# A layer with attention and routed experts: each batch's moments beside the next batch's statistics, half of the routing moved into attention

### What is the reference?

```python
xn = layernorm(x)                                  # x: 8 batches x 1024 tokens x 128
# attention part, on xn
a = layernorm(xn) * g1 + be1
q, k, v = split(a @ qkv_w + qkv_b)                 # 16 heads of 8
kv, z = sum_n (elu(k)+1) v, sum_n (elu(k)+1)       # per batch and head
y = ((elu(q)+1) @ kv) / max((elu(q)+1) @ z, 1e-6)
x1 = xn + y @ out_w + out_b
att = x1 + gelu((layernorm(x1)*g2 + be2) @ w1 + b1) @ w2 + b2
# experts, on xn: 8 experts, 2 for each token
weights, sel = top_k(xn @ gate_w, 2); weights = softmax(weights)
ffn = sum_k weights[k] * (swiglu(xn @ W1[sel] + B1[sel]) @ W2[sel] + B2[sel])
out = x + att + ffn
```

### Which lines change?

Statistics and moments: before, one or two batches were taken together, all statistics first, then a chain of small dependent steps. After, a step of batch b's moments is followed by one statistics instruction of batch b + 1. The inverse for the second normalisation is computed once for all batches.

```diff
+            def moments_of(b):
+                nxt = (lambda t: stat(b + 1, t)) if b + 1 < NBATCH else (lambda t: None)
...
+                v.tensor_tensor(part[:, 2, 0:TPB], sx[1], sx[4], ALU.add).then_inc(s("sums_ready"), 1)
+                nxt(0)
+                dve.wait_ge(s("sums_ready"), b + 1)
...
+                v.tensor_scalar(mv[:, 0, cs], part[:, 2, 0:TPB], 0.5, None, ALU.mult).then_inc(s("mean_ready"), 1)
+                nxt(1)
...
-            norm_batches(2, 3)
+            moments_of(1)
+            apply_batch(0)
+            moments_of(2)
+            fold_cols()
             apply_batch(1)
-            fold_cols()
-            norm_batches(3, 5)
             fold_parts()
-            apply_batch(2)
-            norm_batches(5, 7)
-            for b in (3, 4):
-                apply_batch(b)
-            norm_batches(7, 8)
-            for b in (5, 6, 7):
-                apply_batch(b)
+            for b in range(3, NBATCH):
+                moments_of(b)
+                apply_batch(b - 1)
+            apply_batch(NBATCH - 1)
```

```diff
-            split_weights()
...
-            first_best(0)
-            gate_gap(0)
+            undo_second_norm()
+            split_weight(0)
             for h in range(2):
                 split_a(0, h)
-            slots(0, 0)
-            gate_weights(0)
-            dve.wait_ge(s("gates_ready"), NBATCH)
-            first_best(1)
-            gate_gap(1)
+            best(0, gates[:, ROUTES[0][1], :])
+            count(0)
+            mask_first(0)
+            gate_gap(0)
+            slots(0, 3)
             feature_q(0, 0)
             feature_k(0, 0)
-            slots(1, 7)
+            gate_weights(0)
             feature_q(0, 1)
             feature_k(0, 1)
-            gate_weights(1)
+            dve.wait_ge(s("gates_ready"), NBATCH)
+            best(1, gates[:, ROUTES[1][1], :])
...
                     mask_kv(b + 1)
+                if b == -1:
+                    count(1)
+                    mask_first(1)
...
+            def rest_of_first():
+                split_weight(1)
+                slots(1, 7)
+                gate_gap(1)
```

ScalarE computes the first gate exponential behind `elu_k(0, 0)` and the second behind step -1. TensorE:

```diff
-            rank(0, 0)
             pe.wait_ge(s("gates_ready"), NBATCH - 1)
             project_q(0, 0)
+            project_kv(0, 0)
+            rank(0, 3)
             project_q(0, 1)
...
             pe.wait_ge(s("slots_ready"), 1)
-            project_kv(0, 0)
             project_kv(0, 1)
...
-            rank(1, 7)
+            pe.wait_ge(s("bv_saved"), 1)
+            stay_warm(banks[:, 6, 0:D], 8)
             kv_acc(0)
```

`stay_warm` multiplies the identity with itself, 8 times here and 10 times in step -1 ahead of the transposes; `rank(1, 7)` follows the first `attend`. The feed-forward's bias is no longer a multiplication in each `ff_down`; it is added once to the experts' output bias (a token's two weights sum to 1):

```diff
-                mm(banks[:, bank, :], ones_b[:, 0:P], bias_2[:, :, :].rearrange("p c n -> p (c n)"),
-                   start=True, stop=False)
...
+                v.tensor_tensor(er_raw[0:n3, FE:FE + D], er_raw[0:n3, FE:FE + D], b2_rows[0:n3, :], ALU.add)\
+                    .then_inc(s("er_biased"), 1)
```

Scatters on GpSimd: waits are counted over pairs, and the row numbers and weights of the second 64 blocks are written in two halves, the second of them between blocks 96 and 97 of the sequence. At the experts' start, the first two row tiles are transposed into other banks (4 and 5), and the last second-norm pieces of batch 4 come behind them:

```diff
             for n in range(2):
                 low_x(n)
+            for h in range(2):
+                split_b(MID, h)
+            add_x1(MID)
             for h in range(2):
                 split_a(MID + 2, h)
```

More of the change, by code:

```diff
@@ L98, in layer_kernel @@
         bias_o = sb("bias_o", [P, GT, D], BF16)
-        bias_2 = sb("bias_2", [P, GT, D], BF16)
+        bias_2 = sb("bias_2", [P, 1, D], BF16)
+        b2_rows = sb("b2_rows", [P, D])
         bv_rows = sb("bv_rows", [P, D])
@@ L128, in layer_kernel @@
         first_b = sb("first_b", [P, NE], BF16)
-        reset = [wqkv_raw[:, i * NT * NE // 4:(i + 1) * NT * NE // 4].bitcast(BF16) for i in range(2)]
-        reset.append(sb("reset", [P, NE * NT], BF16)[:, :])
+        reset_all = sb("reset_all", [P, NE * NT], BF16)
         num = sb("num", [P, NE])
@@ L155, in layer_kernel @@
         hh = sb("hh", [P, NF, GT * P])
+        flat_hh = hh[:, :, :].rearrange("p f n -> p (f n)")
+        pick_first = flat_hh[:, 0:NT * NE].rearrange("p (c e) -> p c e", e=NE)
+        reset_half = flat_hh[:, NT * NE:NT * NE + NT * NE // 4].bitcast(BF16)
+        pick_second = w1_raw[:, :].rearrange("p (c e) -> p c e", e=NE)
         ew_ring = sb("ew_ring", [P, RW, H2])
@@ L200, in layer_kernel @@
         ring_in = [s(f"ring_in_{u}") for u in range(RW)]
-        list_dma = [s(f"list_dma_{q}") for q in range(4)]
+        list_dma = [s(f"list_dma_{q}") for q in range(2)]
         back_dma = [s(f"back_dma_{q}") for q in range(4)]
@@ L237, in down_bank, with rows_bank @@
             return 4 if (b, h) == (LAST, 1) else 5
+        def rows_bank(n):
+            return 4 + n if n < 2 else n % 2
         def list_count(q, n):
-            return 16 * ((n - q + 3) // 4)
+            return 16 * (n // 4 * 2 + min(max(n % 4 - 2 * q, 0), 2))
         block = ctx.enter_context(nc.Block())
@@ L294, in load_rows @@
                     sp.wait_ge(s("pad_dma"), 16 * (NE + 1))
-                    for q in range(4):
+                    for q in range(2):
                         sp.wait_ge(list_dma[q], list_count(q, LISTS))
@@ L428, in _, with second_rows @@
                    allow_small_or_imprecise_dtypes=True).then_inc(s("c_first"), 1)
-            g.memset(reset[2], 1.0).then_inc(s("c_reset"), 1)
-            pool.wait_ge(s("c_reset"), 1)
-            g.memset(reset[2].rearrange("p (e c) -> p e c", e=NE)[:, :, 0:1], 0.0).then_inc(s("c_reset"), 1)
+            resets = ((reset_all[:, :], NT), (reset_half, NT // 2))
+            for rows, n in resets:
+                g.memset(rows, 1.0).then_inc(s("c_reset"), 1)
+            pool.wait_ge(s("c_reset"), 2)
+            for rows, n in resets:
+                g.memset(rows.rearrange("p (e c) -> p e c", c=n)[:, :, 0:1], 0.0).then_inc(s("c_reset"), 1)
             for b in range(POOLN):
                 rows_norm(b)
+            g.memset(br_ring[:, :, :], 0.0).then_inc(s("c_ring"), 1)
+            def second_rows(i):
+                cs = ROUTES[i][1]
+                bs = slice(i * NBATCH // 2, (i + 1) * NBATCH // 2)
+                g.iota(ids[:, bs, :], pattern=[[SEQ, NBATCH // 2], [1, TPB]], base=TOKENS + i * NBATCH // 2 * SEQ,
+                       channel_multiplier=TPB).then_inc(s("second_rows"), 1)
+                g.tensor_copy(xn_rows[:, cs, D + 1], top[:, 8, cs]).then_inc(s("second_rows"), 1)
+                pool.wait_ge(s("second_rows"), 2 * i + 2)
             def scatter_rows(n, src, index):
-                free_wait(pool, list_dma[n % 4], 16 * (n // 4))
+                if n % 2 == 0:
+                    free_wait(pool, list_dma[n // 2 % 2], 32 * (n // 4))
                 g.indirect_dma_start(xs, bass.IndirectOffsetOnAxis(ap=index, axis=0), src, None)\
-                    .then_inc(list_dma[n % 4], 16)
+                    .then_inc(list_dma[n // 2 % 2], 16)
             for k in range(2):
@@ L443, in _ @@
                     pool.wait_ge(s("weights_ready"), 4)
[L444 to L450, removed]
                 for c in range(NT):
+                    if k == 1 and c % HALF == 0:
+                        second_rows(c // HALF)
                     if k == 0 and c % HALF == 0:
@@ L512, in bias_rows @@
                 act.wait_ge(s("c_bias"), 4)
-                for dst, c, n in ((bias_k, 0, 2), (bias_v, 1, 1), (bias_o, 2, GT), (bias_2, 3, GT)):
+                for dst, c, n in ((bias_k, 0, 2), (bias_v, 1, 1), (bias_o, 2, GT), (bias_2, 3, 1)):
                     a.activation(dst[0:3, :, :], banks[0:3, 6, c * D:(c + 1) * D].rearrange("p (a d) -> p a d", a=1)
@@ L603, in act_step @@
                     elu_q(b + 2, 1)
-                if att:
+                if att and not split:
                     evac_b(b + 1, 0)
@@ L607, in act_step @@
                     elu_k(b + 2, 1)
-                if att and b + 1 != LAST:
+                if att and b + 1 != LAST and not split:
                     evac_b(b + 1, 1)
@@ L702, in mean_var, with stat @@
                 dve.wait_ge(done, count + 3)
[L704 to L718, removed]
+            def stat(b, t):
+                if t == 0:
+                    dve.wait_ge(x_in[b % 2], 16 * (b // 2) + 16)
+                ins = v.bn_stats(stats[:, b % 2 * TPB + t, :], x_all[:, b * TPB + t, :])
+                if t == TPB - 1:
+                    ins.then_inc(s("st_ready"), 1)
@@ new lines, in moments_of @@
+            def moments_of(b):
+                nxt = (lambda t: stat(b + 1, t)) if b + 1 < NBATCH else (lambda t: None)
+                cs = slice(b * TPB, (b + 1) * TPB)
+                sx = [stats[:, b % 2 * TPB:(b % 2 + 1) * TPB, q] for q in range(6)]
+                dve.wait_ge(s("st_ready"), b + 1)
+                v.tensor_tensor(part[:, 0, 0:TPB], sx[1], sx[4], ALU.subtract)
+                v.tensor_tensor(part[:, 1, 0:TPB], sx[2], sx[5], ALU.add)
+                v.tensor_tensor(part[:, 2, 0:TPB], sx[1], sx[4], ALU.add).then_inc(s("sums_ready"), 1)
+                nxt(0)
+                dve.wait_ge(s("sums_ready"), b + 1)
+                v.scalar_tensor_tensor(part[:, 3, 0:TPB], part[:, 0, 0:TPB], 0.25, part[:, 0, 0:TPB],
```

(128 more changed lines are left out.)

48 lines of the change are left out of this document (17 added, 31 removed).

### What does the profiler show before the change?

How to read it: one execution, slowest core, us unless ns; L and a number is a source line. 1 busy time by engine, 2 the same in 40 slices (tenths; PEclk the granted TensorE clock), 3 DMA queues, 4 the chain that set the end, 5 groups by cost and what they waited for, 6 DMA issues and landing times. The chain is left out here.

```text
span 512.2 us, 11765 instructions
## 1 busy us (share of the span) xinstructions
PE 465.1 (91%) x3592; PEld 425.8 (83%) x3592; DVE 398.1 (78%) x1009; ACT 333.6 (65%) x761; POOL 333.9 (65%) x329
## 2 busy tenths in 40 slices
PE   2689579899899999969999999999999999999985
PEld 2588468778788888959999999999998999887964
DVE  6989687886969886787777777878777777367997
ACT  2587948595756565667767776777777777447232
POOL 8698777777777777707787777877786778500000
PEclk9999799999999999979999999999999999999989
DMA  7500111111141121536768676868687775195234
GB/s 243 161 3 6 49 54 57 51 55 53 44 137 54 52 73 55 157 90 183 233 198 249 191 244 196 254 187 248 206 243 214 206 223 152 30 374 214 84 123 164
DMA packets 47191, 74.42 MB, mean 145 GB/s; under 512 B 9197, under 2 KB 29561, under 8 KB 47130
## 3 DMA queue, kind: packets, MB, share of 16 engines
q1 hardware_dynamic: 38490, 56.62, 36.3%
q0 software_dynamic: 8640, 17.06, 9.7%
HBM read 51.17 MB, written 23.39 MB: 146 GB/s over the span
## 5 line engine op out<-in xcount | busy, mean ns | idle before, releaser
L437 POOL DMA_INDIRECT expert_rows<-xn_rows,slot_u x128 | 127.4, 995 | 40.8 <-issue 38.7
L1474 PE MATMUL banks<-w_ring,hs 128*128 128x128 f32 x568 | 82.9, 282 | 0.5 <-DVE hs L1165 0.5
L1134 DVE TENSOR_TENSOR w_split<-ew_ring,w_split 128x512 fp32r<-128x512 f32 x71 | 49.2, 694 | 40.3 <-ACT w_split L617 40.2
L1474 PEld LDWEIGHTS banks<-w_ring,hs 128*128 128x128 f32 x568 | 75.4, 193 | 1.6 <-DVE hs L1165 0.7
L468 POOL DMA_INDIRECT expert_out<-bb,xg_first x48 | 55.7, 1160 | 31.9 <-ACT bb L658 14.7
L1460 PE MATMUL banks<-xT_p,w_split 128*128 128x256 f32 x426 | 71.6, 297 | 0.0
L1450 PE MATMUL banks<-xT_p,w_split 128*128 128x256 f32 x426 | 69.2, 299 | 2.2 <-DVE xT_p L1152 2.1
L468 POOL DMA_INDIRECT expert_out<-bb,ek x48 | 56.4, 1176 | 16.6 <-issue 12.5
L1326 PE MATMUL banks<-bT_p,w_p 128*128 128x512 f32 x192 | 54.9, 420 | 9.4 <-ACT hh L578 3.2
L468 POOL DMA_INDIRECT expert_out<-bb,x x46 | 52.8, 1147 | 14.1 <-issue 11.6
L1460 PEld LDWEIGHTS banks<-xT_p,w_split 128*128 128x128 f32 x426 | 61.7, 194 | 0.0
(11 more groups left out here) (216 smaller groups left out, 919.3 us busy)
## 6 DMA issues: line engine op xcount, KB each, us to landing
ew_ring<-in_ew SPq DMA_DIRECT2D x71, 256.0 KB
w_ring<-in_ew2g SPq DMA_DIRECT2D x71, 129.0 KB
x_all<-in_src SPq DMA_DIRECT2D x8, 512.0 KB, 4.4
aT_all<-expert_out SPq DMA_DIRECT2D x8, 512.0 KB, 8.3
xn_rows<-expert_out SPq DMA_DIRECT2D x8, 512.0 KB, 9.0
out<-x_all SPq DMA_DIRECT2D x7, 512.0 KB, 2.6
xg_first<-expert_rows SPq DMA_DIRECT2D x24, 132.0 KB
ek<-expert_rows SPq DMA_DIRECT2D x24, 132.0 KB
```

Source lines behind the costliest of these rows:

```text
L437: g.indirect_dma_start(xs, bass.IndirectOffsetOnAxis(ap=index, axis=0), src, None)\
L1134: v.tensor_tensor(w1_split[:, n % RS, 1, :], ew_ring[:, n % RW, :], w1_split[:, n % RS, 0, :], ALU.subtract).then_inc(s("w1_low"), 1)
L1474: mm(banks[:, 6 + n % 2, t * D:(t + 1) * D], hs[:, n % 2, c * MT + t * P:c * MT + (t + 1) * P], w2_ring[:, u, c * D:(c + 1) * D], start=(c ...
```

### What were the times without the change?

| | before |
|---|---|
| median of 3 runs | 514.07 us |
| profiled execution, and its span | 514.62 us, 512.2 us |
| TensorE busy | 465.1 us (91%) |
| VectorE busy | 398.1 us (78%) |
| ScalarE busy | 333.6 us (65%) |
| GpSimd busy | 333.9 us (65%) |

### What was predicted before the run?

The scatters were taken to bound the experts' start at least as much as attention. +0.5 us up to there and about 1.2 us saved behind gave some -0.7 us; with warmer clocks, 513.2 us (510.0 to 516.0).

### Did it help?

Run time went up by 1.3%.

The changed kernel takes 520.44 us (median of 4 runs, 519.48 to 521.6) against 514.08 us (median of 4 runs, 512.91 to 514.75): the ratio is 1.013, with a 95% interval of 1.0105 to 1.0155. It got slower by about 6.4 us.

A forecast was written before the change was run, and what follows sets the result against it.

The forecast's parts named there:

- What the experts wait for: Before the experts: GpSimd's 128 scatters set their start at least as much as the attention, whose gain ends in longer waiting.
- The shorter hand-over at the experts' start: At the experts' start, with an addition moved behind it: returns about 1 us.
- The front: Before the scatters: last transposes some 2.3 us sooner, key/value sums 3 to 4 us sooner, first scatter near 51 us.
- the scatters after the first: GpSimd's scatters up to the experts: rows land about 1.5 us later, after a first scatter at about 51 us.
- a shorter pause between its halves: Between the two halves of the scatters: gives back some 0.3 us.
- The tail: Behind the experts' start: six of the 16 removed bias multiplications, worth about 1.2 us.
- The other side that was named: Scatters start 3 us or more later, TensorE's clock falls in the longer wait: 516.5 us; chance of slower 0.22.

### Why was the prediction wrong?

**Main cause.** The kernel went from 514.08 to 520.44 us because the last of the 128 scatters on GpSimd, which the experts wait for, started 7.33 us later, at 223.58 us. Of that, 1.88 us is the first scatter's later start (51.03 instead of 49.15 us) and 5.45 us a longer sequence from there (172.55 instead of 167.10 us). Two parts of the change cost the time: the waits ahead of the scatters, taken for two scatters at a time, and the routing's new place behind the split of batch 0's transposes. With single waits on four counters put back alone the changed kernel took 516.9 us, with the order of the routing put back alone 516.63 us, with both 513.38 us beside 513.49 us for the kernel before. The pair counting alone, put into the old kernel, cost 3.8 us (517.8 us).

The pairs are not the whole stretch. With single waits the changed kernel's sequence still took 168.76 us, so 3.8 us of the 5.45 us are theirs. The other 1.66 us stayed in that run: the scatters' own durations added up to 129.3 us there and in the change as it is, against 126.4 us before, and the time between them was 1.2 us shorter than before. Why the scatters themselves became longer was not tried.

**What the experts wait for: right.** The forecast said that the scatters set the experts' start at least as much as the attention, and that the attention's gain would end in a longer wait. It did: the attention ended 5.9 us sooner, and TensorE's wait for the first rows grew from 3.11 to 16.35 us. The shorter hand-over at the experts' start, put at about 1 us, gave 0.66 us (7.29 us from the last scatter's start to the experts' first products before, 6.63 us after).

**The front: right, nearly to the number, the last of it by some luck.** Expected were batch 0's copies some 2.3 us sooner (measured 2.07), the first key/value sums 3 to 4 us sooner (3.99), the routing starting near 41.5 us (41.84) and the first scatter near 51 us (51.03). Three other builds with the same front started the first scatter at 51.57, 52.02 and 52.23 us.

**The step that failed: the scatters after the first.** The forecast let the sequence keep its length, less 0.3 us for a shorter pause between its halves, and so let the rows land 1.5 us later. They came 7.35 us later (TensorE took them up at 228.41 instead of 221.06 us). The pause did shrink, by more than forecast (from the last scatter of the first half to the first of the second, 3.22 us before, 1.67 us after), but the sequence grew by 5.45 us in all. The description of the change named the waits over pairs, and the forecast gave them no price: a wait ahead of every second scatter looks like half as many waits. It is also a stricter one. Before, scatter n waited for n - 4; in pairs, an even n waits for n - 4 and n - 3 together. With four counters and the same pairs of waits the median stayed at 520.55 us (four runs, 515.56 to 522.65) and the sequence at 171.69 us, so it is the pattern, not the number of counters. The growth of the scatters' own durations had no place in the forecast either.

The sum closes with the measured terms: experts' start 6.67 us later, the time from there to the end 1.8 us shorter, so 4.9 us in all, which is what the two profiled executions differ by (514.62 and 519.48 us); the medians differ by 6.4 us.

**How much of it is landing time.** Before, a scatter took 2.3 us from issue to landing in the median and 4.1 us at most (over the 64 scatters whose landings the trace has in full), at a step of 1.27 us; three steps are 3.8 us, four are 5.1 us. So a slow landing can fit into four steps and not into three. The changed kernel with pairs of waits on four counters shows it: ahead of scatters 76, 108, 116 and 120 GpSimd stood idle longer than its usual 0.30 us, 2.5 us more in all, and each time the scatter began 0.77 us after the landing of the one three places back, which had taken 3.28 to 4.64 us. In the old kernel with pairs alone such waits made up 1.8 of the 4.24 us. In the changed kernel itself, though, only one such wait shows, 0.5 us beyond the usual 0.30 us; 3.2 of the pairs' 3.8 us lie in one step, behind scatter 112, ahead of which the program waits for nothing. So that pairs cost the time is shown; that they do it by the shorter reach is shown for part of it only, and no run changed the reach by itself, without pairing the waits. The Trainium skill ("DMA: Bandwidth & Descriptors", section "Anatomy of one DMA") gives a transfer on GpSimd's path about 2.0 us plus its bytes over 436 GB/s; for the 67,584 bytes of one scatter (128 rows of 528) that makes an estimate of 2.2 us, and the trace's median of 2.3 us agrees.

**The burst of weights: at most a helper.** SyncE loads the first expert weights, 1.28 MB, in one burst while the last scatters run. The longest step of the changed kernel, 4.45 us, lay inside that burst. With most of the burst moved behind the scatters it was still 2.90 us and the kernel took 518.38 us; in the old kernel with pairs it was 2.84 us before the burst had begun; and with single waits it was 1.27 us beside the whole burst. Each of these lengths is one trace's, so what the burst adds is not shown.

**The tail: right.** Expected were about 1.2 us from the six bias multiplications behind the experts' start. From the end of the last expert product to the end of the span, where the last three batches run and these multiplications stood, it took 73.5 us before and 72.0 us after, and 72.0 to 72.1 us in every other form of the changed kernel; the old one with pairs alone took 73.0 us. From the experts' start to the end the profiled execution took 291.1 us before and 289.3 us after, 1.8 us less. The longer wait cost something there: the granted clock of TensorE was at its lower level of 1.2 GHz in the idle stretch from 217 to 228.4 us (0.50 in the profile), the second tile's first six products took 1.63 us instead of 1.47 us, and the third tile's began 7.55 us after the first tile's instead of 6.92 us, so some 0.6 us.

**The other side that was named** (scatters starting 3 us later, clock falling, 516.5 us) had the right chain and mostly the wrong place on it: the scatters started 1.88 us later, the clock's part was some 0.6 us, and the larger loss came from the stretch.

**Open.** In the four traces with two shared counters the longest step of the second 64 scatters came behind scatter 112, each time (2.84 to 4.45 us), though the program has no wait there; with four counters it was normal (single waits) or 1.91 us (pairs). Why it falls there isn't settled, and most of what the pairs cost in the changed kernel lies there. Open too is how the routing's place makes 3.8 us: the first scatter came only 1.2 us sooner with the order put back alone. With the order put back beside single waits, the median fell by 3.5 us (2.9 us by the ratios to the runs taken beside them) and the first scatter came 2.17 us sooner.

### What carries over to other kernels?

When a chain of small transfers on one queue ends a stage, its step is worth more than the compute around it. Price each wait in it by how many transfers back it reaches, and compare that with the slowest landing, not the median. Merging waits into pairs makes the reach shorter by one, whatever it saves in instructions; here it cost 3.8 us in a kernel where nothing else was changed. And before shortening the work beside such a chain, see which of the two ends last: here 5.9 us of gained attention bought nothing.

### What did the runs show that was not expected?

- Small VectorE instructions took longer beside a GpSimd memset. With the first half of the routing put back ahead of the split, the cast of the slots (128x32) took 1.12 us and the instruction behind it 1.04 us, beside a memset from 46.70 to 48.08 us; in the changed kernel, where the same cast ran after the memset, it took 0.18 us. By these rows some 0.9 us of the first scatter's coming at 49.79 us and not near 47.5 us is due to that; the rest was not looked into. The timeline of VectorE and GpSimd in that run:

```profile
46.70 1.38 POOL L446 MEMSET br_ring<- 128x1536 bf16 x1
47.00 1.12 DVE L950 CAST slot_u<-slot_f 128x32 uint32<-128x32 f32 x1
47.09 1.04 DVE L988 TENSOR_SCALAR top<-top 128x32 f32<-128x32 f32 x1
```

- Runs of one kernel lie several microseconds apart: the old kernel with pairs alone took 515.04 to 519.78 us and the changed one with the order of the routing put back 514.46 to 519.92 us, but also the kernel before, without pairs, 511.56 to 517.31 us. The changed kernel with both parts put back stayed within 512.7 and 514.76 us. Whether waits without slack widen the spread isn't shown.
